# VectorE's order at both ends of a differential attention stage: row sums, norms, rotations, split groups and routing steps rearranged

## The chip, the cores and the metric

One core of one Trainium2 chip. The metric is the device time of one execution in microseconds, the median of three runs; lower is better. A profile of one further execution gives the times of the single instructions.

## The reference

Four batches of 256 tokens with 256 values each (1024 tokens, eight blocks of 128) pass through four layers, each with a layer norm ahead of it and added to its input: gated linear attention, a mixture of 64 experts, differential attention, and the mixture of experts again with the same weights.

```python
x = x + gated_linear_attention(layernorm(x))
x = x + moe(layernorm(x))
x = x + differential_attention(layernorm(x))
x = x + moe(layernorm(x))

# differential attention: 16 heads, each with two score maps of 8 values
q, k = rope(x @ Wq.T), rope(x @ Wk.T)          # 32 maps each
p1, p2 = softmax(q1 k1 * s), softmax(q2 k2 * s)
o = p1 @ v - lam * (p2 @ v)                    # 16 values a head
out = (o * rsqrt(mean(o * o) + eps) * gamma * c) @ Wo.T

# mixture of experts: 8 of 64 experts a token, 128 places an expert
probs = softmax(x @ gate_w.T); w, e = top_k(probs, 8)
pos = running count of e over the tokens
out = sum over the 8 of w * (silu(xg @ w_gate) * (xg @ w_up)) @ w_down
```

## The kernel before

The kernel runs the four layers as four stages. Each stage is one block in which every engine has its own queue of instructions, written out by hand in order; semaphores tie the queues together, and an engine that waits for one holds all that stands behind it in its queue. The change touches the third stage alone, `differential_attention`.

**Its front (376 to 446 us).** The first expert stage leaves eight rows a token in DRAM. They are loaded block by block, and `sum_rows` (L1939 to 1952) adds them to x: TensorE sums x and four of the rows into a PSUM bank (`half_of`, L1589, with `sum_half`, L388), VectorE adds the other four and the bank. `HALVES = 6` says that this holds for blocks 0 to 5; blocks 6 and 7 are summed by VectorE alone. `pair_of` (L1954) does two blocks and their statistics, `norm_pair_vector` (L159) the norm of the pair. TensorE turns the pair (`turn_xn`, L1594; ScalarE copies it to `xnT`), and `project` (L1599) makes q, k and v of a block. VectorE rotates q and k out of PSUM (`turned`, L1970: three products), and GpSimd adds the two parts (L1545). VectorE's queue goes pair 0, norm 0, and then pair j, rotations 2j - 2 and 2j - 1, norm j; the last two rotations follow.

**Split groups.** Scores are made from values split in a high and a low part: VectorE masks the high part and the low part is the difference. For batch 0 VectorE does both, inside the rotations of blocks 2 and 3 (`FIRST_SPLIT`, L1988 and L1990, one of each for q and for k); for later batches VectorE masks (`split_upper`, L1967) and GpSimd subtracts (`split_lower`, L1515). Each batch has eight split groups that TensorE turns (`split_turn`, L1574) and ScalarE copies (`copy_split`, L1854). For batch 0 all eight are turned inside projections 4 to 7, two ahead of each. For later batches they are turned between score steps.

**The score sequences (446 to 571 us).** Each batch has 16 steps of two score maps (`scores`, L1636); VectorE takes the row maxima of each (`max_of`, L2008) and thereby frees one of three banks. From step 11 on, the transposed scores (`across`), exponentials (ScalarE) and values of the batch run 11 steps behind. A last sequence with `end=True` has only these trailing steps. Ahead of the first sequence TensorE waits for all rotations, value copies and split groups.

**The tail (571 to 633 us).** VectorE normalizes the outputs (`outputs_of`, `sums_of`, `roots_of`), TensorE projects them (`turn_o`, `project_o`), VectorE adds them to x (`x_of`) and norms x for the router (`route_norm`). Then, for each of four batches, TensorE turns the normed rows (`route_turn`, L253) and makes logits (`route_logits`, L270), VectorE chooses eight experts (`route_choose`, L280), ranks them and weighs them (`route_ranks`, `route_weights`), ScalarE makes exponentials, TensorE counts positions (`route_positions`). Router work on TensorE begins after the last sequence. The last batch's outputs need, in this order: turned outputs, `outputs_of`, GpSimd's addition, ScalarE's squares, VectorE's `sums_of` and `roots_of`, TensorE's `turn_o` and `project_o`.

## Time and profile before

| | |
|---|---|
| median of 3 runs | 852.37 us (852.14 to 854.66) |
| the profiled execution | 853.22 us |
| its span in the profile | 851.2 us |
| busy: TensorE, VectorE, ScalarE, GpSimd | 79%, 59%, 37%, 40% |
| attention stage: front, score sequences, tail | about 70, 125 and 62 us |

A span is the time from the first to the last instruction of the profile; the 2.0 us between it and the time of the execution lie around it. Times in rows count from the span's start. The timelines list instructions in order of time, those of one kind that follow each other merged; a bracket tells how long the engine stood idle before and who released it. Matmul ends are modelled, so consecutive rows of TensorE overlap a little; distances between starts are safer than sums of durations. TensorE's clock has two levels, 1.2 and 2.4 GHz; the granted clock of a stretch is its mean as a share of the higher one.

### The profile page before, as it was taken

How to read it: one execution, taken by the hardware profiler on the slowest of the kernel's cores; microseconds unless marked ns; L12 is line 12 of the kernel's file. 1: busy time of each engine (PE TensorE's matmuls, PEld its weight loads, DVE VectorE, ACT ScalarE, POOL GpSimd, SP SyncE). 2: the span in 40 equal slices, each digit the busy share in tenths (PEclk: the TensorE clock that was granted, in tenths of full speed). 3: DMA queues.
4: the chain of work that ended last, by engine and by line, in shares of the span. 5: the costliest groups of instructions: out<-in, count | busy, mean ns of one | idle time of the engine just before them, and what ended most of it. 6: DMA issues, size and time to landing. Idle time of an engine off the chain costs nothing. (4 is left out here: it accounts for less than half of the span.)

```text
span 851.2 us, 16296 instructions
## 1 busy us (share of the span) xinstructions
PE 671.1 (79%) x4710; PEld 502.5 (59%) x4710; DVE 504.2 (59%) x1434; ACT 312.1 (37%) x742; POOL 336.9 (40%) x348
## 2 busy tenths in 40 slices
PE   4889999657888888857675888888548878889758
PEld 1346576646777777645443555555437767767536
DVE  3666675575555555416848688888655545546315
ACT  2544543231333333340131677775212333333310
POOL 2000101004777777751121232210115777777740
PEclk9999999766999999989795899999657999999969
DMA  9993000033888884349896000000113888884348
GB/s 303 299 348 104 0 0 1 1 124 92 250 258 262 264 264 155 118 176 384 213 310 220 2 2 1 2 3 1 38 45 115 271 244 260 253 239 148 113 173 331
DMA packets 130181, 135.84 MB, mean 160 GB/s; under 512 B 10793, under 2 KB 117242, under 8 KB 128083
## 3 DMA queue, kind: packets, MB, share of 16 engines
q1 hardware_dynamic: 115794, 94.04, 35.0%
q0 software_dynamic: 14336, 41.17, 15.7%
q8 instruction: 27, 0.44, 0.2%
q14 instruction: 24, 0.19, 0.1%
HBM read 98.21 MB, written 37.75 MB: 160 GB/s over the span
## 5 line engine op out<-in xcount | busy, mean ns | idle before, releaser
L1060 POOL DMA_INDIRECT moe_xg<-xn_rows,moe_row x128 | 140.3, 1096 | 119.8 <-issue 104.8
L1067 POOL DMA_INDIRECT y_rows<-moe_y,moe_y_row x128 | 135.0, 1055 | 40.1 <-issue 33.0
L1139 PE MATMUL moe_bank<-all_ring,moe_xgT 128*128 (+1 forms) x512 | 148.5, 414 | 0.0
L1235 ACT ACTIVATE moe_y<-moe_bank,moe_weight 128x256 f32<-128x256 f32 x128 | 60.7, 474 | 147.4 <-DMA y_rows<-moe_y,moe_y_row 142.8
L1350 DVE TENSOR_TENSOR moe_h<-moe_act_g,moe_bank 128x128 f32<-128x128 f32 x128 | 36.8, 287 | 111.1 <-ACT moe_act_g L1222 109.6
L1139 PEld LDWEIGHTS moe_bank<-all_ring,moe_xgT 128*128 128x128 f32 x512 | 95.2, 207 | 7.7
L2008 DVE TENSOR_REDUCE diff_neg_max<-diff_p_a 128x2 f32<-128x512 f32 x128 | 82.4, 687 | 22.9 <-PE diff_p_a L1640 22.2
L1120 PEld LDWEIGHTS moe_bank<-all_cb,moe_hot 128*128 128x128 bf16 x1024 | 78.9, 161 | 20.7 <-DVE moe_hot L1318 19.9
L1120 PE MATMUL moe_bank<-all_cb,moe_hot 128*128 128x2 bf16 x1024 | 78.5, 198 | 15.8 <-DVE moe_hot L1318 14.9
L1318 DVE TENSOR_TENSOR moe_hot<-all_cb,both_pos 128x1024 bf16<-128x1024 bf16 x128 | 87.8, 690 | 2.4 <-PEq L86 1.7
L1154 PE MATMUL moe_bank<-all_ring,moe_hT 128*128 (+1 forms) x256 | 81.4, 401 | 8.9 <-ACT moe_hT L1228 8.7
L1343 DVE TENSOR_SCALAR moe_xgT<-moe_bank 128x256 f32<-128x256 f32 x128 | 54.1, 423 | 54.1 <-PE moe_bank L1129 53.6
L1129 PE MATMUL moe_bank<-all_cf,moe_xg 128*128 128x128 f32 x256 | 53.9, 294 | 37.8 <-DMA moe_xg<-xn_rows,moe_row 37.8
L1866 ACT ACTIVATE diff_prob<-diff_p_b 128x512 f32<-128x512 f32 x128 | 69.5, 595 | 26.6 <-PE diff_p_b L1651 25.6
L1129 PEld LDWEIGHTS moe_bank<-all_cf,moe_xg 128*128 128x128 f32 x256 | 32.3, 149 | 56.8 <-DMA moe_xg<-xn_rows,moe_row 48.6
L580 PE MATMUL gla_pa<-gla_xnT,gla_wqk_head 128*128 128x512 f32 x128 | 60.1, 613 | 7.3 <-DVE gla_ks L840 5.5
L1222 ACT ACTIVATE moe_act_g<-moe_bank 128x128 f32<-128x128 f32 x128 | 35.2, 275 | 81.0 <-PE moe_bank L1139 80.5
L1154 PEld LDWEIGHTS moe_bank<-all_ring,moe_hT 128*128 128x128 f32 x256 | 48.5, 196 | 22.5 <-issue 9.7
L1640 PE MATMUL diff_p_a<-diff_splitT 32*128 32x256 f32 x256 | 35.4, 354 | 24.8 <-ACT diff_prob L1866 13.9
L1523 POOL TENSOR_TENSOR diff_o_now<-diff_part_o 128x128 f32<-128x128 f32 x16 | 7.4, 460 | 96.1 <-DVE diff_part_o L2034 96.1
L1640 PEld LDWEIGHTS diff_p_a<-diff_splitT 32*128 32x128 f32 x256 | 22.1, 204 | 38.7 <-issue 24.4
L580 PEld LDWEIGHTS gla_pa<-gla_xnT,gla_wqk_head 128*128 128x128 f32 x128 | 23.7, 194 | 35.3 <-issue 24.1
(280 smaller groups left out, 1173.5 us busy)
## 6 DMA issues: line engine op xcount, KB each, us to landing
all_ring<-in_L_ffn_w_gate_dram SPq DMA_DIRECT2D x128, 128.0 KB
all_ring<-in_L_ffn_w_up_dram SPq DMA_DIRECT2D x128, 128.0 KB
all_ring<-in_L_ffn_w_down_dram SPq DMA_DIRECT2D x32, 512.0 KB
y_rows<-all_zero SPq DMA_DIRECT2D x2, 8192.0 KB, 26.5
all_ring<-y_rows SPq DMA_DIRECT2D x16, 1024.0 KB, 11.7
moe_xg<-xn_rows,moe_row POOLq DMA_INDIRECT x128, 3.8
y_rows<-moe_y,moe_y_row POOLq DMA_INDIRECT x128, 4.5
all_x<-ttn_a_hidden_states_dram SPq DMA_DIRECT2D x2, 512.0 KB, 4.1
```

The costliest lines, as they stand in the source:

```text
L580: last = pe.matmul(out[:, c, :], lhsT[k], rhs[k][:, c * 512:(c + 1) * 512], start=(k == 0), stop=(k == len(lhsT) - 1))
L1060: pool.indirect_dma_start(xg[k + j][:, :], None, table[:, :], bass.IndirectOffsetOnAxis(ap=row[k // FIN][:, j:j + 1], axis=0), bounds_chec ...
L1067: pool.indirect_dma_start(g.y_rows[:, :], bass.IndirectOffsetOnAxis(ap=y_row[k][:, 0:1], axis=0), y[k % NY][:, :], None, bounds_check=TOK ...
L1120: last = pe.matmul(p_tab[:, (k % FIN) * 2:(k % FIN) * 2 + 2], hot[k % 2][:, :, n], g.numbers[:, n, :], start=(n == 0), stop=(n == NT - 1))
L1129: last = pe.transpose(p_x[k % 2][:, c * P:(c + 1) * P], xg[k][:, c * P:(c + 1) * P], ident)
L1139: last = pe.matmul(p_gu[k % 2][:, 0:2 * F], xgT[k % 2][:, c, :], g.ring[:, ds(slot, 1), c * 2 * F:(c + 1) * 2 * F].rearrange("p e f -> p ( ...
L1154: pe.matmul(p_y[k % 2][:, 0:D], hT[k % 2][:, :], g.ring[:, ds(slot, 1), KD * 2 * F:WEXP].rearrange("p e d -> p (e d)"), start=True, stop=T ...
L1235: act.activation(y[k % NY][:, :], p_y[k % 2][:, 0:D], ACT.Copy, scale=weight[k][:, 0:1]).then_inc(s.y_ready, 1)
L1318: dve.tensor_tensor(hot[k % 2][:, :, :], g.slot_number, pos[:, ds(e, 1), :].to_broadcast([P, CAP, NT]), ALU.is_equal).then_inc(s.hot_ready, 1)
L1640: last = pe.matmul(p_a[RING_OF[j % 16]][:, t * SEQ:(t + 1) * SEQ], splitT[q:q + 32, 0, j // GROUP, t * P:(t + 1) * P], splitT[q:q + 32, 1, ...
L1866: act.activation(prob[j // GROUP % 2][:, j % GROUP, :], p_b[RING_OF[j % 16]][:, :], ACT.Exp).then_inc(s.exp_ready, 1)
L2008: dve.tensor_reduce(neg_max[j // 16][:, :, j % GROUP, j // GROUP % 4], p_a[RING_OF[j % 16]].rearrange("p (t s) -> p t s", t=2), AX_X, ALU.max,
```

## The change

`HALVES` becomes 8. VectorE's front queue becomes pair 0, norm 0, pair 1, norm 1, rotations 0 and 1, pair 2, norm 2, rotations 2 and 3, the two masks of batch 0's split, pair 3, norm 3, rotations 4 to 7. The two subtractions of that split go to GpSimd, behind its fourth addition. Half sums move in TensorE's queue. Only two split groups of batch 0 are turned ahead of the sequences, before the last `turn_xn`; the other six are turned between the first sequence's steps 0 to 10. The wait for all rotations ahead of the first sequence is split up over steps 0, 1 and 11. In the last sequence `route_turn` and `route_logits` of batches 0 and 1 and `route_turn` of batch 2 are put behind steps 8 to 12, with other banks, and the positions take another bank. In VectorE's tail, choices, ranks and weights change places.

```diff
-HALVES = 6
+HALVES = 8
...
-FIRST_SPLIT = (2, 3)
+FIRST_GROUPS = 2
...
-        turn_bank = (p_a[0], p_b[0], p_a[0], p_b[0])
-        logit_bank = (p_a[2], p_b[2], p_a[2], p_b[2])
-        p_pos = p_a[1]
+        turn_bank = (p_a[0], p_a[0], p_a[0], p_b[0])
+        logit_bank = (p_a[2], p_a[1], p_a[2], p_b[2])
+        p_pos = p_w
...
-        def first_groups(n):
-
-            k = n - (NT - NG // 2)
-            return range(2 * k, 2 * k + 2) if k >= 0 else ()
...
-                for n in range(NT):
+
+                def add_turned(n):
                     pool.wait_ge(s.turn_step, 3 * n + 3)
                     pool.tensor_tensor(qk[:, :, n, :], qk[:, :, n, :], turn[n % 2][:, :, :], ALU.add).then_inc(s.qk_ready, 1)
+
+                def first_lower(kind):
+                    high, low, src = split_parts(0, kind)
+                    pool.wait_ge(s.split_step, kind + 1)
+                    pool.tensor_tensor(low, src, high, ALU.subtract).then_inc(s.split_ready, 1)
+
+                for n in range(4):
+                    add_turned(n)
+                for kind in range(2):
+                    first_lower(kind)
+                for n in range(4, NT):
+                    add_turned(n)
...
-                        if group >= 2:
-                            pe.wait_ge(s.splitT_ready, group - 1)
...
-                    for group in first_groups(n):
-                        if group < 2:
-                            pe.wait_ge(s.x_ready, HALVES)
-                        split_turn(0, group, p_t[group % 2])
...
                 turn_xn(0)
                 half_of(3)
                 project(0)
-                half_of(4)
                 project(1)
                 turn_xn(1)
+                half_of(4)
                 half_of(5)
                 project(2)
                 project(3)
                 turn_xn(2)
+                half_of(6)
+                half_of(7)
                 project(4)
                 project(5)
+                pe.wait_ge(s.x_ready, HALVES)
+                for group in range(FIRST_GROUPS):
+                    split_turn(0, group, p_t[group])
                 turn_xn(3)
                 project(6)
                 project(7)
...
+                        if first and r == 1:
+                            pe.wait_ge(s.turn_step, 3 * (NT - 1))
+                        if first and r == LAG:
+                            pe.wait_ge(s.turn_step, 3 * NT)
...
-                                pe.wait_ge(s.maxT_ready, 1)
+                                pe.wait_ge(s.splitT_ready, NG)
...
-                        elif r < 12 and r % 2 == 0 and not (first or end):
-                            if r == 0:
+                        elif r < 12 and r % 2 == 0 and not end:
+                            if first:
+                                if r == 0:
+                                    pe.wait_ge(s.v_ready, NT)
+                                elif r < 10:
+                                    pe.wait_ge(s.splitT_ready, r // 2 + 2)
+                                else:
+                                    pe.wait_ge(s.maxT_ready, 1)
+                            elif r == 0:
...
-                            if not first:
-                                pe.wait_ge(s.splitT_ready, NG * b + 7)
+                            pe.wait_ge(s.splitT_ready, NG * b + 7)
                             turn_max(b, 0)
...
-
-                pe.wait_ge(s.turn_step, 3 * NT)
-                pe.wait_ge(s.v_ready, NT)
-                pe.wait_ge(s.splitT_ready, NG)
+                                route_turn(pe, rt, g, 0, turn_bank[0])
+                            if r == 9:
+                                route_logits(pe, rt, g, 0, logit_bank[0])
+                                route_turn(pe, rt, g, 1, turn_bank[1])
+                            if r == 11:
+                                pe.wait_ge(g.x_step, g.x_steps + 3)
+                                route_logits(pe, rt, g, 1, logit_bank[1])
+                            if r == 12:
+                                route_turn(pe, rt, g, 2, turn_bank[2])
+
...
-                pe.wait_ge(rt.xn_ready, 2)
-                pe.wait_ge(s.oT_ready, 3)
-                route_turn(pe, rt, g, 0, turn_bank[0])
-                route_turn(pe, rt, g, 1, turn_bank[1])
-                pe.wait_ge(g.x_step, g.x_steps + 2)
-                route_logits(pe, rt, g, 0, logit_bank[0])
-                route_logits(pe, rt, g, 1, logit_bank[1])
-                route_turn(pe, rt, g, 2, turn_bank[2])
+                pe.wait_ge(rt.exp_ready, 2)
+                route_logits(pe, rt, g, 2, logit_bank[2])
+                pe.wait_ge(s.part_ready, 4 * BATCH + 4)
+                route_positions(pe, rt, g, 0, p_pos)
+                route_positions(pe, rt, g, 1, p_pos)
                 turn_o(3)
-                for j in (0, 1):
-                    pe.wait_ge(rt.chosen_ready, j + 1)
-                    pe.wait_ge(rt.exp_ready, 2 * j + 2)
-                    if j == 0:
-                        route_logits(pe, rt, g, 2, logit_bank[2])
                 project_o(3)
-                pe.wait_ge(g.x_step, g.x_steps + 3)
-                for j in range(3):
-                    route_positions(pe, rt, g, j, p_pos)
+                route_positions(pe, rt, g, 2, p_pos)
                 route_turn(pe, rt, g, 3, turn_bank[3])
                 route_logits(pe, rt, g, 3, logit_bank[3])
                 route_positions(pe, rt, g, 3, p_pos)
...
-                        elif r % 2 == 1 and r < 12 and not (first or end):
+                        elif r % 2 == 1 and r < 12 and not end:
                             copy_split(b, (r + 3) // 2, p_w)
...
+                        if end and r in (9, 10):
+                            route_copy(act, rt, r - 9, turn_bank[r - 9])
                         if not (first and r < LAG or end and r >= LAG):
                             exps_of(*((b, r - LAG) if r >= LAG else (b - 1, AH + r - LAG)))
...
-                    for group in first_groups(n):
-                        copy_split(0, group, p_t[group % 2])
...
+                    if j == 3:
+                        for group in range(FIRST_GROUPS):
+                            copy_split(0, group, p_t[group])
                     norm_turn_scalar(act, ln, xnT, (banks[0], banks[1]) * 2, [j])
...
-                route_copy(act, rt, 0, turn_bank[0])
-                route_copy(act, rt, 1, turn_bank[1])
+                route_copy(act, rt, 2, turn_bank[2])
+                route_exps(act, rt, 0, logit_bank[0])
                 squares_of(BATCH - 1)
-                route_exps(act, rt, 0, logit_bank[0])
                 route_exps(act, rt, 1, logit_bank[1])
-                route_copy(act, rt, 2, turn_bank[2])
                 copy_oT(3)
                 route_exps(act, rt, 2, logit_bank[2])
                 route_copy(act, rt, 3, turn_bank[3])
...
-                    if n in FIRST_SPLIT:
...
-                            dve.wait_ge(s.qk_ready, 2)
-                        dve.tensor_scalar(high.bitcast(I32), src.bitcast(I32), HI_MASK, None, ALU.bitwise_and).then_inc(s.split_step, 1)
-                        dve.wait_ge(s.split_step, kind + 1)
-                        dve.tensor_tensor(low, src, high, ALU.subtract).then_inc(s.split_ready, 1)
...
-                pair_of(0)
-                norm_pair_vector(dve, ln, g, 0)
-                for j in range(1, NT // 2):
+
+                def first_upper(kind):
+                    high, _, src = split_parts(0, kind)
+                    dve.wait_ge(s.qk_ready, 2)
+                    dve.tensor_scalar(high.bitcast(I32), src.bitcast(I32), HI_MASK, None, ALU.bitwise_and).then_inc(s.split_step, 1)
+
+                for j in range(2):
                     pair_of(j)
-                    turned(2 * j - 2)
-                    turned(2 * j - 1)
                     norm_pair_vector(dve, ln, g, j)
-                turned(NT - 2)
-                turned(NT - 1)
+                turned(0)
+                turned(1)
+                pair_of(2)
+                norm_pair_vector(dve, ln, g, 2)
+                turned(2)
+                turned(3)
+                first_upper(0)
+                first_upper(1)
+                pair_of(3)
+                norm_pair_vector(dve, ln, g, 3)
+                for n in range(4, NT):
+                    turned(n)
...
                 outputs_of(BATCH - 1, 2)
+                route_choose(dve, rt, 0, logit_bank[0])
                 outputs_of(BATCH - 1, 3)
-                route_choose(dve, rt, 0, logit_bank[0])
+                route_choose(dve, rt, 1, logit_bank[1])
                 route_ranks(dve, rt, g, 0)
-                route_choose(dve, rt, 1, logit_bank[1])
-                route_ranks(dve, rt, g, 1)
                 sums_of(3)
                 roots_of(3, 1, 2 * (ROOT_STEPS + 1))
+                route_choose(dve, rt, 2, logit_bank[2])
                 route_weights(dve, rt, g, 0)
-                route_choose(dve, rt, 2, logit_bank[2])
+                route_ranks(dve, rt, g, 1)
                 route_weights(dve, rt, g, 1)
-                route_ranks(dve, rt, g, 2)
                 x_of(3)
                 route_norm(dve, rt, g, 6, 2, 8 + 2 * ROOT_STEPS)
+                route_ranks(dve, rt, g, 2)
                 route_weights(dve, rt, g, 2)
                 route_choose(dve, rt, 3, logit_bank[3])
                 route_ranks(dve, rt, g, 3)
```

## Rows read from the trace of the kernel before

**Rows 1.** Timeline of VectorE, front: start us, length us, instruction, idle before.

```profile
388.68 0.17 DVE L150 TENSOR_SCALAR diff_ln_var<-diff_ln_mean_var 128x2 f32<-128x2 f32 x1
...
390.76 1.14 DVE L1947 TENSOR_TENSOR all_ring<-all_ring 128x512 f32<-128x512 f32 x2
...
393.82 0.42 DVE L1952 TENSOR_TENSOR all_x<-diff_p_b,all_ring 128x256 f32<-128x256 f32 x1 [0.41 <-PE diff_p_b L394]
...
395.35 0.17 DVE L150 TENSOR_SCALAR diff_ln_var<-diff_ln_mean_var 128x2 f32<-128x2 f32 x1
...
414.68 0.68 DVE L1979 TENSOR_TENSOR diff_qk<-diff_p_b,all_cf 128x512 f32<-128x512 f32 x1
...
415.95 0.68 DVE L1988 TENSOR_SCALAR diff_split<-diff_qk 128x1024 int32<-128x1024 int32 x1
...
446.33 5.30 DVE L2008 TENSOR_REDUCE diff_neg_max<-diff_p_a 128x2 f32<-128x512 f32 x8 [0.59 <-PE diff_p_a L1640]
```

**Rows 2.** Timeline of TensorE, front.

```profile
393.55 1.88 PE L1609 MATMUL diff_p_a<-both_wT,diff_xnT 128*128 128x512 f32 x4
...
396.13 0.59 PE L390 MATMUL diff_p_b<-all_x,all_cf 128*128 128x256 f32 x2
...
398.29 1.88 PE L1609 MATMUL diff_p_b<-both_wT,diff_xnT 128*128 128x512 f32 x4
...
435.26 0.63 PE L190 MATMUL diff_p_a<-all_cf,both_xn 128*128 128x128 f32 x4 [3.40 <-DVE both_xn L175]
436.57 1.97 PE L1584 MATMUL diff_p_b<-all_cf,diff_split 128*128 128x128 f32 x8 [0.69 <-ACT diff_xnT L198]
438.33 2.56 PE L1609 MATMUL diff_p_a<-both_wT,diff_xnT 128*128 128x512 f32 x4
...
441.60 1.04 PE L1584 MATMUL diff_p_b<-all_cf,diff_split 128*128 128x128 f32 x8
```

**Rows 3.** Timelines of TensorE, VectorE and ScalarE, tail, in order of time.

```profile
595.14 0.38 PE L1655 MATMUL diff_p_b<-diff_splitT 32*128 32x256 f32 x2 [1.17 <-ACT diff_prob L1866]
...
600.88 0.63 PE L1702 MATMUL diff_p_w<-all_cf,diff_oT_now 128*128 128x128 f32 x4 [1.04 <-ACT diff_oT_now L1873]
...
602.11 0.42 DVE L2034 TENSOR_TENSOR diff_part_o<-diff_p_w,diff_over 128x256 f32<-128x256 f32 x1
...
602.72 1.08 PE L275 MATMUL diff_p_a<-both_gwT,diff_turn 128*128 128x64 f32 x8 [0.34 <-ACT diff_turn L267]
...
604.10 0.63 ACT L1882 ACTIVATE diff_sq<-diff_sq 128x512 f32<-128x512 f32 x1 [1.04 <-POOL diff_sq L1534]
...
606.59 0.34 DVE L286 MAX8 diff_rt_top<-diff_p_b 128x8 f32<-128x64 f32 x2
...
608.39 0.67 DVE L2060 TENSOR_REDUCE diff_sum_sq<-diff_sq 128x32 f32<-128x512 f32 x1
...
613.98 0.60 ACT L1877 ACTIVATE diff_xnT<-diff_p_o 128x512 f32<-128x512 f32 x1 [4.91 <-PE diff_p_o L1717]
...
615.33 3.73 PE L1729 MATMUL diff_p_b<-both_wT,diff_xnT 128*128 128x256 f32 x8
```

**Rows 4.** Timelines of GpSimd and VectorE, front, where both work.

```profile
401.64 1.26 POOL L1545 TENSOR_TENSOR diff_qk<-diff_qk,diff_turn 128x512 f32<-128x512 f32 x1 [3.47 <-DVE diff_turn L1982]
401.67 1.25 DVE L166 TENSOR_TENSOR diff_ln_fix<-diff_ln_var,diff_ln_rstd 128x2 f32<-128x2 f32 x1
...
412.59 2.17 DVE L1990 TENSOR_TENSOR diff_split<-diff_qk,diff_split 128x1024 f32<-128x1024 f32 x1
...
445.82 1.26 POOL L1545 TENSOR_TENSOR diff_qk<-diff_qk,diff_turn 128x512 f32<-128x512 f32 x1 [2.19 <-DVE diff_turn L1982]
```

**Rows 5.** Busy times, 450 to 470 us (PEclk: granted clock), and TensorE's timeline there.

```profile
450.00:470.00 20.00, 11.36 (x78) 7.70 (x79) 16.39 (x32) 5.37 (x9) 4.26 (x6) 0.50 0.53 177
...
460.35 0.79 PE L1640 MATMUL diff_p_a<-diff_splitT 32*128 32x256 f32 x4 [0.76 <-DVE diff_neg_max L2008]
...
466.73 1.11 PE L1584 MATMUL diff_p_w<-all_cf,diff_split 128*128 128x128 f32 x4
```

More of the change, by code:

```diff
@@ L1982, in turned @@
                         dve.tensor_tensor(tmp[:, :, :, :, i], pair[:, :, :, :, 1 - i], sin, ALU.mult).then_inc(s.turn_step, 1)
-                    if n in FIRST_SPLIT:
-                        kind = FIRST_SPLIT.index(n)
-                        high, low, src = split_parts(0, kind)
-                        if kind == 0:
-                            dve.wait_ge(s.qk_ready, 2)
-                        dve.tensor_scalar(high.bitcast(I32), src.bitcast(I32), HI_MASK, None, ALU.bitwise_and).then_inc(s.split_step, 1)
-                        dve.wait_ge(s.split_step, kind + 1)
-                        dve.tensor_tensor(low, src, high, ALU.subtract).then_inc(s.split_ready, 1)
-                pair_of(0)
-                norm_pair_vector(dve, ln, g, 0)
-                for j in range(1, NT // 2):
+                def first_upper(kind):
[3 more added lines that the diff above has]
+                for j in range(2):
                     pair_of(j)
-                    turned(2 * j - 2)
-                    turned(2 * j - 1)
                     norm_pair_vector(dve, ln, g, j)
-                turned(NT - 2)
-                turned(NT - 1)
+                turned(0)
[10 more added lines that the diff above has]
+                    turned(n)
                 def max_of(b, r):
```

## The prediction

> **What bounds the kernel now.** The page comes first: no engine is busy over the whole span, and the chain of waits that ended last begins only at 632 us, in the second expert stage, which the change does not touch. The attention stage before it (376 to 632 us) runs from end to end, so I read it by the timelines of its engines, and look for the wait that ends last at its two edges. The first edge is the first row maximum at 446.33 us [rows 1]: from there a long chain of score steps follows in a fixed order. Up to it VectorE's queue sets the pace: TensorE idles 3.40 us for a normed pair before the last turn [rows 2], and then the last two projections still run, with nothing beside them. The second edge is the routing tail: the last squares are done at 604.73 us, but VectorE gets to their sum only at 608.39 us, because two choices stand ahead of it in its queue, and TensorE starts the last output projection at 615.33 us, 0.75 us after its input was copied, because logits stand ahead of it [rows 3].
>
> **Front, unit costs.** On VectorE: from a pair's variance to the next instruction after its norm 2.08 us (388.68 to 390.76); a pair's row sums and statistics 4.59 us less the 0.41 us of waiting, 4.18; one rotation 1.27 us (414.68 to 415.95); masking the high half of one split 0.68 us [rows 1]. On TensorE: a projection 2.58 us (393.55 to 396.13), a half sum 2.16 us (396.13 to 398.29), turning a pair until its copy can be used 1.31 us (435.26 to 436.57), and a projection just after a pause 3.27 us (438.33 to 441.60) [rows 2]. With HALVES at 8 the last pair costs VectorE 4.18 us like the others, and TensorE two more half sums, 4.3 us.
>
> **Front, an unknown: GpSimd beside VectorE.** The two subtractions (L1990) leave VectorE for GpSimd. No row shows one of that size there. The nearest is the addition of 512 elements a partition, 1.26 us; twice the elements give 2.5 us each, an estimate. More important, the two engines hold each other: while that addition ran from 401.64 us, a VectorE product of two elements took 1.25 us and ended with it; and L1990 took 2.17 us beside another. A maximum over a score bank was not stretched: eight took 5.30 us while an addition ran from 445.82 us [rows 1, 4]. So I let each GpSimd operation that meets VectorE work between two SBUF tensors (row sums, masks) cost VectorE its whole length, and a rotation, which reads PSUM, nothing. From both sides: nothing for any (6.3 us less on the last pair), or the full 1.26 us for two rotations as well (2.5 us more).
>
> The Trainium skill, page "SBUF — State Buffer", section "Who interferes with whom", says that a VectorE instruction with two SBUF inputs contends with a GpSimd instruction that reads SBUF, and whichever started first blocks the other wholly. The 1.25 us product agrees [rows 4]. By that rule too a subtraction moved to GpSimd is not hidden behind row sums, which speaks against this part of the change; taking it as free would give the first rival below.
>
> **Front, the sum.** VectorE is free after the second norm at 395.35 + 2.08 = 397.4 us. Rotations 0 and 1 end at 400.0 (their projections end by 398.7 on TensorE, as the half sum between them is moved back). Third pair and norm, 6.26, plus one addition, 1.26: 407.5. Rotations 2 and 3: 410.0. Two masks: 411.4. The fourth pair, 4.18, is held by one addition and two subtractions, 1.26 + 5.0: variance at 421.8, normed pair at 423.9. TensorE meanwhile does its own list without a gap: from 393.55 two projections, a turn (about 0.5), two half sums, two projections, a turn, two half sums, two projections, which end at 418.8. Then it waits for the last row sum and for the two subtractions, turns two split groups, and only behind these stand the last turn and projections 6 and 7; they have their wait in VectorE's norm anyway. Turn at 423.9, projection 6 at 425.2, projection 7 at 428.5; its first half (1.88) and the last rotation (1.27) end at 431.6, where the first maximum can start instead of 446.33: **14.7 us less**. Without any holding, TensorE's list is the bound: 418.8 + about 1.0 for two groups + 1.31 + 2.58 + 1.88 + 1.27 = 426.8, 19.5 us less.
>
> **First score sequence.** Six groups are now turned between its steps, at the even steps 0 to 10, each copied by ScalarE, which has nothing else there. In 450 to 470 us the granted clock was 0.50, the 1.2 GHz level; a step is 0.79 us of scores and 0.76 of waiting for VectorE, and a turned group of that time took 1.11 us [rows 5]. So an even step grows from 1.55 to about 1.77 us (0.79 + 1.11 less small overlaps), 0.22 x 6 = 1.3 us. If the first four steps, which were at the high level (eight maxima in 5.30 us, 1.33 a step [rows 1]), fall to the low one too, 0.9 us more. At the high level the turns hide in the wait. Bounds 0 to 2.2; I take **1.5 us more**. The waits at steps 0, 1 and 11 for copies and rotations are met by then: at step 0 nothing but the second score step is queued behind the wait for the last value copy, and VectorE's first two maxima (1.33) cover it. GpSimd and SyncE queue nothing new; SyncE's expert loads and the clearing of y_rows start earlier and are needed only in the next stage.
>
> **Tail.** With the new order only the second choice and one rank step stand between the last outputs (602.53) and the sum. Half of what stood there before, 1.80 us (606.59 to 608.39 is one choice and its ranks), ends at 604.3, so the sum waits for the squares: about 604.85 instead of 608.39, 3.5 us. The output projection no longer follows logits of batch 2: 0.65 us. Together 4.2. Against it, TensorE does three turns and two pairs of logits ahead of the last turned outputs: 1.08 us for each pair of logits and about 0.5 for each turn, 3.7; the idle times there, 1.17 and 1.04 us, take 2.2 of it [rows 3]. The steps behind the new waits (the cross products of steps 9 and 10 behind a ScalarE copy, the last values behind x_of(2)) then come up to 1.5 us late; since these instructions also keep TensorE from idling into the low level (logits of step 9 run beside exponentials), I take 0.7. Positions now wait for the last outputs, since p_pos moved to p_w; they have until the end. Choices and weights moved past the last roots lie in VectorE's wait for the projection, and ranks and weights of batch 2 behind the last norm in its wait for the logits. **3.5 us less**, between 1.5 and 4.2.
>
> **Result.** 14.7 - 1.5 + 3.5 = 16.7 us. The profiled execution took 853.22 us (span 851.2 and 2.0 around it): 836.5 by it. Against the median of 852.37 us: **835.7 us**.
>
> **Rivals.** (1) GpSimd does not hold VectorE's row sums, or little: 19.5 - 1.5 + 3.5 = 21.5 less, 830.9 us. For it: TensorE's list has room; against it: the 1.25 us row. (2) The extra turns keep TensorE at the high level through the first sequence. In 450 to 470 us it did 11.36 us of work at 1.2 GHz, which at 2.4 GHz is 5.7 us less; I count 4 of them (an estimate, as VectorE then sets the step at 1.33), and the 1.5 us fall away: 14.7 + 4 + 3.5 = 22.2 less, 830.2 us. Against it: scores and half the turns still leave it idle much of each step, and it comes in from a pause. (3) The tail gains nothing, as the last outputs slip as far as the sum gains: 13.2 less, 839.2 us. (4) Slower: the subtractions on GpSimd, of broadcast and strided operands, are far slower than the addition. TensorE waits for both ahead of the last turn, so at T us each the front loses 2 (T - 2.5); the whole gain is gone at T = 10.9 and it is slower by 0.3% from 12.2 on. At 13 us it would be 856.7 us. For it: operands of another shape; against it: VectorE's own 2.17 us for the same operands, holding included.
>
> **Chances.** My sum 0.60 (its own range 832 to 839), rival 1 0.13, rival 2 0.12, rival 3 0.09, rival 4 0.03, and 0.03 that gains and losses meet near zero. Together with the bounds (rotations held too 838.2, tail at its low end with them 840) the range is 829 to 840.5 us. A difference of 0.3%, 2.6 us, is about what a measurement of this kernel can tell from none. Faster by more than that 0.94, within it 0.03, slower 0.03.
>
> **What would show it.** First maximum near 431.6 us: at 427 rival 1 is right, over 435 GpSimd or the clock is worse than summed. GpSimd's two subtractions near 2.5 us and VectorE row sums of over 2 us beside them. Even steps of the first sequence near 1.8 us at a granted clock of 0.50; if that reads 1.00 there, rival 2. In the tail, from the last outputs to the sum of squares about 2.3 us instead of 5.9, and no logits between the last turn and its projection. It would be wrong if the second expert stage changes its length, which I hold equal.

## The result and the profile after

| | median (lowest to highest), us | n | ratio to the kernel before, 95% interval |
|---|---|---|---|
| before, beside it | 852.25 (850.24 to 854.66) | 4 | |
| changed kernel | 840.71 (836.42 to 845.94) | 4 | 0.9864 [0.9817, 0.9911] |
| before, second comparison | 853.21 (847.34 to 855.45) | 20 | |
| changed kernel, second comparison | 842.67 (838.67 to 846.81) | 7 | 0.9898 [0.9860, 0.9935] |

The change makes the kernel faster by 10.5 to 11.5 us. The forecast was 16.7 us less, 835.7 us, with a range of 829.0 to 840.5; the first median lies 0.2 us above that range, the second 2.2 us. The profiled execution of the first comparison took 836.42 us (span 834.4), as if the sum's 836.5 had come out. It had not, and the agreement is luck: that execution was the lowest of all eleven, and its attention stage, from the first half sum to the first one-hot row of the second expert stage, is 13.25 us shorter than before (254.43 to 241.18), not 16.7. The other 3.6 us lie in stages that the change does not touch (1.2 ahead of it, 2.4 behind).

From the page of the changed kernel, the span and the engines' busy time, share and instructions (PE is TensorE, PEld its weight loads, DVE VectorE, ACT ScalarE, POOL GpSimd):

```profile
span 834.4 us, 16333 instructions
PE 672.9 (81%) x4730; PEld 504.8 (61%) x4730; DVE 501.8 (60%) x1430; ACT 311.2 (37%) x742; POOL 341.7 (41%) x350
```

**Front.** Timeline of VectorE in the changed kernel, from the last but one norm to the first maximum; it answers to [rows 1]. Columns as there: start, length, instruction, idle before.

```profile
408.01 2.40 DVE L2001 TENSOR_SCALAR diff_split<-diff_qk 128x1024 int32<-128x1024 int32 x2
410.34 5.38 DVE L1961 TENSOR_TENSOR all_ring<-all_ring 128x512 f32<-128x512 f32 x2
...
416.09 1.14 DVE L1961 TENSOR_TENSOR all_ring<-all_ring 128x512 f32<-128x512 f32 x2
...
418.80 0.17 DVE L150 TENSOR_SCALAR diff_ln_var<-diff_ln_mean_var 128x2 f32<-128x2 f32 x1
...
426.70 0.69 DVE L1993 TENSOR_TENSOR diff_qk<-diff_p_a,all_cf 128x512 f32<-128x512 f32 x1 [3.22 <-PE diff_p_a L1611]
...
430.74 3.97 DVE L2025 TENSOR_REDUCE diff_neg_max<-diff_p_a 128x2 f32<-128x512 f32 x6
```

GpSimd's two subtractions in the same kernel:

```profile
409.83 5.61 POOL L1546 TENSOR_TENSOR diff_split<-diff_qk,diff_split 128x1024 f32<-128x1024 f32 x2
```

Two equal pairs of row sums stand there: 1.14 us alone, 5.38 us beside the subtractions (409.83 to 415.44). The two masks ahead of them took 0.73 and 1.75 us; the longer one ran beside GpSimd's fourth addition, which ended at 409.86. TensorE's timeline of the same stretch answers to [rows 2]:

```profile
417.75 1.09 PE L1590 MATMUL diff_p_b<-all_cf,diff_split 128*128 128x128 f32 x8 [0.90 <-DVE all_x L1966]
421.11 1.09 PE L190 MATMUL diff_p_a<-all_cf,both_xn 128*128 128x128 f32 x4 [2.27 <-DVE both_xn L175]
422.88 3.78 PE L1611 MATMUL diff_p_a<-both_wT,diff_xnT 128*128 128x512 f32 x4 [0.69 <-ACT diff_xnT L198]
...
427.53 1.88 PE L1611 MATMUL diff_p_b<-both_wT,diff_xnT 128*128 128x512 f32 x4
```

Its idle time is 2.27 us here instead of 3.40 [rows 2], the turn is at the low clock level (1.09 us against 0.63), and projection 6 takes 4.65 us (422.88 to 427.53). The first maximum comes 53.72 us after the stage's first half sum instead of 68.15: 14.4 us less.

**First score sequence.** Busy times by stretch in the profiled execution of the changed kernel (us, busy time of TensorE, its weight loads, VectorE, ScalarE and GpSimd with counts, granted clock, DMA share, GB/s):

```profile
420.00:440.00 20.00, 15.41 (x61) 9.04 (x61) 14.07 (x29) 3.88 (x8) 5.06 (x4) 0.67 1.04 337
440.00:460.00 20.00, 15.69 (x108) 10.37 (x106) 13.56 (x27) 8.36 (x14) 5.69 (x8) 0.50 0.62 210
460.00:480.00 20.00, 16.75 (x228) 10.84 (x228) 15.59 (x34) 15.02 (x28) 3.75 (x6) 0.97 0.01 2
```

TensorE's steps there, one with a turned group and its neighbours:

```profile
435.83 0.79 PE L1647 MATMUL diff_p_a<-diff_splitT 32*128 32x256 f32 x4 [0.87 <-DVE diff_neg_max L2025]
436.55 1.11 PE L1590 MATMUL diff_p_w<-all_cf,diff_split 128*128 128x128 f32 x4
437.60 0.79 PE L1647 MATMUL diff_p_a<-diff_splitT 32*128 32x256 f32 x4
439.27 0.79 PE L1647 MATMUL diff_p_a<-diff_splitT 32*128 32x256 f32 x4 [0.88 <-DVE diff_neg_max L2025]
```

An even step takes 1.77 us (435.83 to 437.60), as summed, an odd one 1.67 (437.60 to 439.27) instead of 1.55. So the granted clock of 0.50, the 1.2 GHz level, stayed where [rows 5] had it, and the turns did not lift it.

**Tail.** VectorE and TensorE around the last sum of squares, in order of time; these rows answer to [rows 3]:

```profile
590.30 0.63 PE L1709 MATMUL diff_p_w<-all_cf,diff_oT_now 128*128 128x128 f32 x4 [0.46 <-ACT diff_oT_now L1886]
591.53 0.42 DVE L2051 TENSOR_TENSOR diff_part_o<-diff_p_w,diff_over 128x256 f32<-128x256 f32 x1
593.24 1.63 DVE L308 TENSOR_TENSOR_SCAN both_extra<-diff_qk,all_cf 128x64 f32<-128x64 bf16 x2
593.52 0.63 ACT L1895 ACTIVATE diff_sq<-diff_sq 128x512 f32<-128x512 f32 x1 [2.29 <-POOL diff_sq L1529]
594.80 0.65 DVE L2077 TENSOR_REDUCE diff_sum_sq<-diff_sq 128x32 f32<-128x512 f32 x1
...
599.22 1.12 PE L1724 MATMUL diff_p_o<-all_cf,both_xn 128*128 128x128 f32 x4 [5.36 <-DVE both_xn L2063]
601.03 3.62 PE L1736 MATMUL diff_p_b<-both_wT,diff_xnT 128*128 128x256 f32 x8 [0.69 <-ACT diff_xnT L1890]
```

From the last outputs to the sum are now 3.27 us (591.53 to 594.80) against 6.28 (602.11 to 608.39), 3.0 less, and the projection starts as soon as its input is copied.

**Where the time went.** I cut the stage of each profiled execution at the same instructions (starts in the timelines): the first half sum, the first maximum, the outputs that end the score sequences (`outputs_of(2, 3)`), the last batch's outputs (`outputs_of(3, 3)`) and the first one-hot row of the next stage. The executions of two later experiments (warm_root, warm_last) have the same front and sequences as the changed kernel, and stand here for them.

| us | front | sequences | to the last outputs | rest | stage |
|---|---|---|---|---|---|
| before | 68.15 | 124.97 | 30.25 | 31.06 | 254.43 |
| changed, first profile | 53.72 | 126.95 | 33.28 | 27.23 | 241.18 |
| changed, second profile | 55.48 | 133.33 | 30.47 | 27.38 | 246.66 |
| same front, warm_last | 53.92 | 126.95 | 33.29 | | |
| same front, warm_root | 55.37 | 133.32 | 30.45 | | |

Front and sequences together are about 12.4 us shorter than before in two executions and 4.4 us in the other two, 8 us apart; over the whole stage the two profiles of the changed kernel are 5.5 us apart, as the last outputs follow the sequences 2.8 us sooner in the second. The second profiled execution, 842.67 us, is the median of its seven. The eleven timed executions, from 836.42 to 846.81 us, go with the clock that TensorE was granted over each: 0.907, 0.906 and 0.906 in the three shortest, 0.892 to 0.897 in the four longest.

### The profile page after: what moved, and what is told of

It is laid out like the page before. It is cut to its first block and busy times, and to the rows that moved or that the text cites. A ratio compares the mean times of both kernels' runs of the same rounds, so it can differ in the third digit from the quotient of the medians.

```text
span 834.4 us, 16333 instructions
## 1 busy us (share of the span) xinstructions
PE 672.9 (81%) x4730; PEld 504.8 (61%) x4730; DVE 501.8 (60%) x1430; ACT 311.2 (37%) x742; POOL 341.7 (41%) x350
## 5 line engine op out<-in xcount | busy, mean ns | idle before, releaser
L580 PE MATMUL gla_pa<-gla_xnT,gla_wqk_head 128*128 128x512 f32 x128 | 58.4, 599 | 6.8 <-DVE gla_ks L840 5.0
L1228 ACT ACTIVATE moe_hT<-moe_bank 128x128 f32<-128x128 f32 x128 | 35.5, 278 | 24.1 <-PE moe_bank L1148 23.9
```

What stands on the lines that cost most here:

```text
L580: last = pe.matmul(out[:, c, :], lhsT[k], rhs[k][:, c * 512:(c + 1) * 512], start=(k == 0), stop=(k == len(lhsT) - 1))
```

## The experiments

**1. The same kernel again (after_again).** No edit; a second profile, beside experiments 2 to 4 on the same chip.

> The changed kernel once more. Theory A (the clock): the executions of the changed kernel differ by what TensorE's granted clock does in pauses, and the profiled execution at 836.42 us was one of the lucky ones; this one has its median near 840 us with a spread of several us, and its profile, if it is slower, shows the loss in stretches at the 1.2 GHz level, not in other waits. Theory B (a fixed cost): the executions agree within 2 us and the profile repeats the first one.

Measured: 842.67 us, profiled execution 842.67. Its busy times by stretch:

```profile
420.00:440.00 20.00, 14.91 (x59) 9.15 (x60) 13.62 (x33) 4.28 (x10) 5.06 (x4) 0.76 1.05 325
440.00:460.00 20.00, 14.82 (x97) 10.28 (x99) 15.12 (x31) 7.97 (x14) 4.93 (x7) 0.50 0.73 248
460.00:480.00 20.00, 18.36 (x150) 11.00 (x147) 9.61 (x19) 10.05 (x19) 1.23 (x3) 0.50 0.01 1
```

The low level did not end at 461 us, as in the first profile, but at 481.5. By then the second batch's steps were running, which carry transposed scores and values too, and TensorE is busy 18.36 of 20 us. There it sets the pace, and the lower clock is paid almost in full: a step's values take 1.94 us instead of 1.07. In 460 to 480 us it got through 150 matmuls where the first profile has 228. TensorE's timeline, first and second profile: the first scores of the second batch, the values of one step, the first scores of the third batch.

```profile
462.14 0.38 PE L1647 MATMUL diff_p_a<-diff_splitT 32*128 32x256 f32 x2 [1.00 <-DVE diff_neg_max L2025]
...
462.81 1.07 PE L1689 MATMUL diff_p_o<-diff_prob,diff_v 128*32 128x256 f32 x16
...
494.18 0.38 PE L1647 MATMUL diff_p_a<-diff_splitT 32*128 32x256 f32 x2 [0.52 <-ACT diff_prob L1879]
```

```profile
464.94 0.58 PE L1647 MATMUL diff_p_a<-diff_splitT 32*128 32x256 f32 x2 [0.99 <-DVE diff_neg_max L2025]
...
466.10 1.94 PE L1689 MATMUL diff_p_o<-diff_prob,diff_v 128*32 128x256 f32 x16
...
503.39 0.38 PE L1647 MATMUL diff_p_a<-diff_splitT 32*128 32x256 f32 x2 [0.51 <-ACT diff_prob L1879]
```

So the second batch's 16 steps took 32.0 us in the first profile, as before (475.77 to 507.81), and 38.5 in the second. The first batch's 16 steps took 31.9 us in both (from 430.20 and 433.02 us), against 30.0 before (from 445.80). The difference between the two executions lies in the second batch.

**2. The front alone (front_only).** The tail's order, banks and router steps as before.

```diff
-        turn_bank = (p_a[0], p_a[0], p_a[0], p_b[0])
-        logit_bank = (p_a[2], p_a[1], p_a[2], p_b[2])
-        p_pos = p_w
+        turn_bank = (p_a[0], p_b[0], p_a[0], p_b[0])
+        logit_bank = (p_a[2], p_b[2], p_a[2], p_b[2])
+        p_pos = p_a[1]
...
-                                route_turn(pe, rt, g, 0, turn_bank[0])
```

> The front of the change alone (half sums, order of row sums, norms and rotations, the subtraction on GpSimd, split groups between the first score steps); the tail as before. By the sums: 14.4 us less ahead of the first maximum and 2.0 more in the first sequence, so about 840 us against 852. If the tail gives nothing (rival 3 of the prediction) it equals the whole change, about 840.7 measured; if the tail gives 3.6, it is that much above the whole change, 843 to 844.

Measured: 844.75 us (839.92 to 847.63, n = 8), ratio 0.991 [0.988, 0.994]. Front 55.88 us, sequences 128.30, a length between the two of the changed kernel; the low level lasted from 440 to 470 us here. So front and first sequence alone bring 8.5 us (853.21 less 844.75), less than the 12 that were expected, and the tail on top of them 2.1 (844.75 less 842.67).

**3. The tail alone (tail_only).** Front and first sequence as before.

```diff
-HALVES = 8
+HALVES = 6
...
-                    first_lower(kind)
```

> The tail of the change alone; the front and the first sequence as before. By the sum of the tail 3.5 us less than before, 848.7; by rival 3 no difference, 852. Its profile should show 3.8 us from the last outputs to the sum of squares, as the changed kernel has, and the first maximum near 446.

Measured: 851.85 us (845.98 to 853.83, n = 12), ratio 0.9982 [0.9960, 1.0005]: 1.4 us instead of the 3.5 of the sum, and no change lies within the interval. The two parts add to 9.8 us; both together brought 10.5. In its profile the sum of squares follows the last outputs by 3.27 us (609.30 to 612.57), as in the changed kernel. The gain at that place is there; what was given back ahead of it is point 4 below.

```profile
609.30 0.42 DVE L2033 TENSOR_TENSOR diff_part_o<-diff_p_w,diff_over 128x256 f32<-128x256 f32 x1
...
612.57 0.65 DVE L2059 TENSOR_REDUCE diff_sum_sq<-diff_sq 128x32 f32<-128x512 f32 x1
```

**4. The two subtractions back on VectorE (sub_dve).** They stand behind the masks in VectorE's queue; all else of the change stays.

```diff
-                for kind in range(2):
-                    first_lower(kind)
...
+                for kind in range(2):
+                    high, low, src = split_parts(0, kind)
+                    dve.wait_ge(s.split_step, kind + 1)
+                    dve.tensor_tensor(low, src, high, ALU.subtract).then_inc(s.split_ready, 1)
```

> The changed kernel with the two subtractions of batch 0 back on VectorE, right behind the masks. If GpSimd's hold is what the fourth pair's row sums pay (5.38 us instead of 1.14 for the first two), they take 1.14 us again, VectorE pays 2 x 1.1 for the subtractions, and the first maximum comes about 2 us earlier than the 430.74 of the changed kernel; total about 2 us less. If the hold does not cost anything at the end (TensorE's list is the bound) there is no difference.

Measured: 837.06 us (833.84 to 839.76, n = 6), ratio 0.9823 [0.9787, 0.9860], 5.6 us below the 842.67 of experiment 1. VectorE's timeline:

```profile
410.95 2.40 DVE L1992 TENSOR_SCALAR diff_split<-diff_qk 128x1024 int32<-128x1024 int32 x2
413.28 2.35 DVE L2008 TENSOR_TENSOR diff_split<-diff_qk,diff_split 128x1024 f32<-128x1024 f32 x2
415.55 1.14 DVE L1952 TENSOR_TENSOR all_ring<-all_ring 128x512 f32<-128x512 f32 x2
```

The subtractions cost VectorE 2.27 us (413.28 to 415.55) and give back 4.24 (5.38 less 1.14): about 2 us better on VectorE than with the help of GpSimd. In the profiles the front is 51.82 us against 53.72 and 55.48, 1.9 to 3.7 less. So the hold between the two engines, predicted as a cost, is shown by this: what GpSimd took off VectorE's list, it took back with interest. The profiles differ in the sequences too, 127.06 us here against 133.33 in experiment 1, the same two outcomes as above; the run does not show that the edit chose between them, nor how much of the 5.6 us, more than twice what was expected, is the edit's.

**5. Filled pauses (warm_seq).** The changed kernel with matmuls whose results nobody reads: one ahead of the two split groups, two ahead of the last turn and one behind it, and one in each of six steps of the first sequence. Nothing of the computation is left out.

```diff
+                def fill(bank, *widths):
+                    for width in widths:
+                        pe.matmul(bank[:, 0:width], ident, wT[:, 0, 0:2, :].rearrange("p a n -> p (a n)")[:, 0:width],
+                                  start=True, stop=True)
...
+                fill(p_a[0], 512, 512)
...
+                        if first and r in (1, 3, 5, 7, 11, 13):
+                            fill(p_o, 384 if r < LAG else 256)
```

> The changed kernel plus matmuls whose results nobody reads, in TensorE's pauses: four ahead of and around the last turn, and one (384 columns, later 256) behind the score steps 1, 3, 5, 7, 11 and 13 of the first sequence. Theory A (the 1.2 GHz level is what is paid): the granted clock stays at 1.00 from 415 to 480 us, the first half of projection 6 takes 1.9 us instead of 3.8, and the stretch from the first maximum to the last outputs of the third batch, 127.0 and 133.3 us in two executions of the changed kernel, shrinks to about 122; 6 to 10 us less than the changed kernel, about 833, with a smaller spread. Theory B (VectorE and ScalarE set the steps anyway): the extra matmuls change nothing or cost up to 2 us.

Measured: 832.84 us (830.42 to 839.14, n = 6), ratio 0.9774 [0.9736, 0.9812], so 8 to 10 us below the changed kernel's two medians (the kernel before reads 853.04 beside experiments 5 to 8, as in the other comparisons within 2 us). In its profiled execution, at 837.52 us one of the longer ones, the clock did not stay at 1.00 to 480 us, as expected: it is 1.00 up to 440 us and then 0.57 and 0.91, and the sequences take 126.64 us instead of the expected 122:

```profile
420.00:440.00 20.00, 18.11 (x85) 9.92 (x84) 17.11 (x41) 5.48 (x12) 5.81 (x6) 1.00 1.01 319
440.00:460.00 20.00, 18.22 (x116) 11.13 (x116) 13.72 (x27) 9.18 (x16) 4.94 (x7) 0.57 0.76 257
460.00:480.00 20.00, 17.36 (x218) 10.92 (x218) 14.80 (x33) 13.82 (x27) 3.77 (x6) 0.91 0.01 2
```

More work on TensorE made the kernel faster, with nothing else changed, so the clock that TensorE is granted has a part in what the changed kernel lacks against the forecast. How large a part, this profile does not show, as its sequences are hardly shorter than in the first profile of the changed kernel; experiments 9 and 10, with the clock at 1.00 through the sequences, do.

**6. and 7. Filled roots (warm_root) and a filled end (warm_last).** The changed kernel with two unread matmuls ahead of the first `turn_o` of the last sequence (the first hunk below), or with five ahead of the last `turn_o` and four ahead of the last `route_turn` (the other two).

```diff
+                            if r == 2:
+                                pe.wait_ge(s.max_ready, NQ * BATCH)
+                                fill(p_a[2], 512, 256)
...
+                fill(p_b[0], 512, 512, 512, 512, 512)
...
+                fill(p_o, 512, 512, 512, 512)
```

> The changed kernel plus two such matmuls in the 1.55 us in which TensorE waits for the first normed outputs in the tail. Theory A: the stretch from the outputs of the last batch's first pair to the first x_of, 4.0 us in one execution of the changed kernel and 1.2 in another, is 1.2 always; 1 to 3 us less at the median, 838 to 841. Theory B: 4.0 there has another cause and comes up again.

> The changed kernel plus five such matmuls ahead of the last output turn and four ahead of the last routing turn, where TensorE waits 5.4 and 4.8 us for VectorE. Theory A: the last projection takes 2.0 instead of 3.6 us, the last logits 1.1 instead of 2.0, the two turns half; 3 to 3.5 us less than the changed kernel, about 838.5. Theory B: these steps are hidden or the fill is too short; no difference.

Measured: 840.07 us (833.91 to 843.52, n = 6), ratio 0.9833 [0.9789, 0.9878], and 839.31 us (834.40 to 841.38, n = 6), ratio 0.9834 [0.9798, 0.9870]. Against 840.71 and 842.67 neither difference stands out of the spread of 10 us. In the profiles: with the roots filled, the stretch from the outputs of the last batch's first pair to the first `x_of` took 1.20 us, but it took that without a fill as well (experiment 1: 1.20; first profile: 4.01), so this run tells nothing apart. With the end filled, TensorE's granted clock reads 1.00 where the changed kernel has 0.85 (580 to 600 us), the last turn took 0.66 us instead of 1.12, and the stretch from the sum of squares to the next stage's first one-hot row 21.61 us instead of 23.40: 1.8 less, about half of what was expected. First the changed kernel, then warm_last:

```profile
580.00:600.00 20.00, 13.22 (x124) 9.56 (x116) 16.77 (x72) 7.54 (x20) 3.22 (x5) 0.85 0.12 41
```

```profile
580.00:600.00 20.00, 18.49 (x156) 12.33 (x154) 16.55 (x73) 9.62 (x23) 3.22 (x5) 1.00 0.12 41
```

**8. and 9. Both remedies (sub_warm, sub_warm2).** Experiment 4 with the fills of 5 to 7; then with more of them in the first sequence.

```diff
-                        if first and r in (1, 3, 5, 7, 11, 13):
-                            fill(p_o, 384 if r < LAG else 256)
+                        if first and 1 <= r <= 13 and r != 12:
+                            fill(p_o, {1: 384, 3: 384, 5: 512, 6: 256, 7: 512, 8: 256, 9: 256, 11: 512, 13: 512}.get(r, 128))
```

> All the fills together, on the kernel with the subtractions back on VectorE (837.06 without fills). Theory A: the parts add: 2.5 less in the tail, 1 to 3 at the first normed outputs, 5 to 9 at front and first sequence; 825 to 828, the fastest of all. Theory B: 837 or slower.

> As the kernel with all fills and the subtractions on VectorE (832.13 us), with more unread matmuls in the first sequence: also behind steps 2, 4, 6, 8, 9 and 10, and wider ones behind 5, 7, 11 and 13. There the granted clock fell at 439 us, behind the steps in which VectorE masks the next batch's split. Theory A: with these pauses filled the level stays at 2.4 GHz through the first sequence, and the stretch from the first maximum to the last outputs of the third batch falls from 125.3 to 121 to 123 us; 2 to 4 us less at the median, 828 to 830. Theory B: the extra matmuls delay the scores as much as the clock gives back; 831 to 834.

Measured: 832.13 us (826.82 to 832.54, n = 5), ratio 0.9754 [0.9722, 0.9785]; and 828.28 us (822.51 to 831.71, n = 6), ratio 0.9707 [0.9668, 0.9747], beside a kernel before of 854.12. The first lies between what its two theories expected (825 to 828, or 837 and slower): the parts do not add in full. The second is the fastest version of this study, 12 to 14 us below the changed kernel. In its profile the clock does not fall in 420 to 480 us at all:

```profile
420.00:440.00 20.00, 18.84 (x95) 10.63 (x93) 16.55 (x33) 3.88 (x8) 7.54 (x8) 1.00 1.07 350
440.00:460.00 20.00, 16.82 (x197) 10.46 (x196) 14.64 (x28) 14.46 (x27) 2.85 (x4) 1.00 0.49 167
460.00:480.00 20.00, 17.34 (x234) 11.09 (x234) 17.13 (x38) 15.57 (x30) 4.57 (x8) 1.00 0.01 2
```

The score sequences take 121.51 us, against 126.95 and 133.33 in the changed kernel and 124.97 before. Now VectorE sets the first steps, 1.32 us each (twelve maxima for six steps of two maps without a gap):

```profile
426.63 7.95 DVE L2035 TENSOR_REDUCE diff_neg_max<-diff_p_a 128x2 f32<-128x512 f32 x12
```

**10. The fill in the kernel before (before_fill).** Only the first sequence of the kernel before is filled, one unread matmul behind each of its steps 0 to 13.

```diff
+                        if first and r in range(14):
+                            fill(p_o, 384 if r < LAG else 256)
```

> The kernel before, with an unread matmul (384 columns, 256 from step 11 on) behind each of the steps 0 to 13 of its first sequence, and nothing else. Theory A: its first sequence, too, was paid at the 1.2 GHz level (0.50 from 450 to 470 us); with the clock held it is 4 to 6 us faster than before, 847 to 849. Theory B: VectorE sets its steps whatever TensorE's clock is: no difference or up to 2 us slower.

Measured: 848.22 us (842.81 to 854.22, n = 12), ratio 0.9943 [0.9912, 0.9974]: 5.9 us less than the 854.12 beside it. The stretch that [rows 5] show at 0.50 reads 0.93 and 1.00, and the sequences take 120.11 us instead of 124.97:

```profile
440.00:460.00 20.00, 18.55 (x79) 10.57 (x80) 12.87 (x25) 3.05 (x6) 3.95 (x4) 0.93 1.07 370
460.00:480.00 20.00, 17.00 (x186) 10.21 (x184) 16.81 (x32) 12.47 (x23) 4.28 (x6) 1.00 0.15 49
```

So some 5 us of what the fills gain lay in the kernel before already. The 2.0 to 8.4 us by which the changed kernel's sequences grew come on top of that. With the clock at 1.00 the sequences of the old and of the new order, 120.11 and 121.51 us, are 1.4 us apart (the new order with more fills), so most of the growth is time at the low level.

## Why the prediction was right and wrong

1. **The front's 14.7 us: right in size, with two errors that met.** Measured were 14.4 us in the first profile and 12.7 in the second. Of this spread 1.2 us stand there already at the variance of the first pair, ahead of all that the change moves; from the second pair's variance on, where the sum begins, the gain is 13.7 and 13.2 us. VectorE was held as predicted in kind, but for less: the last pair's row sums by 4.24 us instead of 6.26, since the fourth addition was through before they began; it held the second mask instead, and the two masks took 2.33 us (408.01 to 410.34) instead of 1.36. Projection 6, costed at 3.27 us, took 4.65, at the low clock level. Rival 1, no holding, is refuted by the pair of 5.38 us and by experiment 4. The subtractions took 2.8 us each (5.61 for two), close to the estimate of 2.5, so rival 4 falls too. The Trainium skill, page "SBUF — State Buffer", section "Who interferes with whom", says that a VectorE instruction with two SBUF inputs contends with a GpSimd instruction that reads SBUF, by an exclusive lock. The row sums agree: they end 0.3 us after GpSimd's 5.61 us.

2. **The first score sequence: the step that failed.** "Bounds 0 to 2.2; I take **1.5 us more**" counted the turned groups and four steps that fall to the low level, and took the low level to last as it did in the trace of before. The even step's 1.77 us was right, and the first batch's own 16 steps grew by 2.0 us in both profiles, within the bounds. What the term left out is that the low level can outlast these steps. Before, it ran from 450 to 474 us; in the changed kernel from 434 to 461 us or from 437 to 481.5, there far into the second batch's steps, in which TensorE, not VectorE, sets the pace: they took 38.5 us instead of 32.0. So the sequences grew by 2.0 us in two profiled executions and by 8.4 in two. The second profile, at the median of its seven executions, shows what is missing: its stage gains 7.77 us instead of 16.7, and of the 8.9 us between them 6.9 are the sequences (8.4 instead of 1.5), 2.0 the front and none the tail. In the first profile the stage gains 13.25, and there it is the tail that falls short (point 4). A range built on one profiled execution could not show this spread; an upper bound from the second batch's steps at half the clock would have.

3. **Rival 2, the clock: false as put, but the right quantity.** The turns did not keep TensorE at 2.4 GHz: the granted clock is 0.50 from 434 us on. What that costs was counted as 4 us there, and is more: sub_warm2, with the clock at 1.00, has sequences 5.4 us shorter than the first profile of the changed kernel and 11.8 shorter than the second.

4. **The tail's 3.5 us: near where it was counted, not seen whole in the median.** In the second profile the stretches behind the sequences are 3.46 us shorter than before (61.31 to 57.85), in the first 0.80 (to 60.51). The sum of squares comes 3.0 us earlier instead of 3.5, since VectorE's scans beside GpSimd took 1.63 us (593.24) and the sum waits for them 0.65 us after the squares are done: GpSimd holds VectorE here too, which the sum had not counted in the tail. The projection gains its 0.65 us. Of the delay ahead of the last outputs, put at 0.7, the stretch from `x_of(2)` to them shows 0.23 us against the profile of before (8.44 against 8.21), but 1.6 against other executions of the old order (6.83 in front_only, 6.84 in before_fill). The large difference is elsewhere: the stretch from the outputs of the last batch's first pair to the first `x_of` took 1.2 us in the profile of before and in the second of the changed kernel, and 3.8 to 4.3 in the seven other profiles that have no fill there, of either order. Ahead of it TensorE pauses 1.55 us for the first normed outputs, both before and after. After that pause the clock stayed at 1.00 in the kernel before and in the second profile of the changed one, and fell to 0.50 in the first; the sum has no term for this. Like beside like, with the fall, the stretches behind the sequences took 62.6 and 61.5 us in the old order (front_only, before_fill) and 60.3 to 60.7 in the new (first profile, tail_only, sub_dve, warm_seq): 0.8 to 2.3 us less, not 3.5. Windows of 3 us from the pause on, first before, then changed:

```profile
574.60:577.60 3.00, 1.45 (x23) 0.66 (x22) 2.76 (x9) 1.60 (x3) 0.47 (x1) 1.00 0.00 0
577.60:580.60 3.00, 3.00 (x32) 2.39 (x36) 2.69 (x12) 2.29 (x5) 0.00 (x0) 1.00 0.00 0
```

```profile
561.00:564.00 3.00, 1.45 (x23) 0.66 (x22) 2.76 (x9) 1.60 (x3) 0.46 (x1) 0.90 0.00 0
564.00:567.00 3.00, 3.00 (x17) 2.44 (x18) 2.69 (x12) 1.41 (x3) 0.00 (x0) 0.50 0.00 0
```

   So rival 3, a tail without gain, is false at its place, yet the end-to-end gain of the tail (1.4 us alone, with 0 inside the interval, and 2.1 on top of the front) is short of 3.5.

5. **The base of the sum.** "It would be wrong if the second expert stage changes its length, which I hold equal": from its first one-hot row to the end it took 218.6 us before and 215.4 to 218.1 in the other profiles, whatever was changed. One execution carries up to 3 us of this kind, and the sum was made against an execution at the long end of it.

What stays open: why the clock comes back at 461 us in one execution and at 481.5 in another of the same kernel. The two profiles differ in where the low stretch begins by 3 us and in the pauses ahead of it, and no run here sets them apart on purpose.

## What to carry to other kernels

Moving a small operation to an idle engine is worth its time only if the two engines do not hold each other while it runs: here 2.3 us taken off VectorE cost it 4.2. Where a stretch of the trace shows TensorE at the lower clock, give that stretch an upper bound that reaches on into the steps that TensorE bounds, and look at two profiled executions before trusting one. And where TensorE waits in short steps for another engine, unread matmuls in its pauses are a cheap trial: with both remedies the changed kernel went from 840.7 and 842.7 to 828.3 us.

## What the runs showed of the hardware that was not expected

The clock that TensorE is granted is not a function of the instruction list alone: the same kernel stayed at 0.50 for 27 us in one execution and for 44 in another, and the same pause of 1.55 us left it at 1.00 or took it to 0.50. In the low stretch TensorE was far from idle: 15.69 of 20 us in 440 to 460 us, and 18.36 in the next 20 us of the second profile, at 0.50 all the while. The fills that shorten TensorE's waits in the first sequence, 0.87 us in every other step, keep its clock at 1.00 there (sub_warm2, before_fill). The Trainium skill, page "TensorE: Matmul & The Clock Gate", section "A second HAM failure mode: psum-queue depth-cycling", tells of a kernel whose short idle times between groups of matmuls make the clock go back and forth. The first sequence has such idle times, but in the first profile its clock did not go back and forth from 434 to 461 us: it stayed low.

A scan of 64 columns on VectorE was held beside GpSimd as well: two took 1.63 us beside GpSimd's addition at 593.46 us (1.27 us long), and two others 0.59 us (600.87) when GpSimd was idle.
